# The relation-score table in three bf16 parts: six bf16 products for two fp32 ones

## The diff under test

The source table is kept in three bf16 parts instead of one fp32 table, in the way in which the destination table is already kept. `group` splits `s_out` by a second `split3` where it copied it, `keep` moves the three parts to `s_split` by a second ScalarE copy, `at_lo` becomes bf16, and each lookup half is the sum of three bf16 products, one for each part, accumulated in PSUM. The gather and its table in memory stay as they are.

```diff
-        def relation_project(x, wrel, rel_b, dsplit, xnm, s_table):
+        def relation_project(x, wrel, rel_b, dsplit, xnm, s_split):
...
+                s_rest = sb(done, "s_rest", [P, G * R16])
+                s_parts = sb(done, "s_parts", [P, 3 * G * R16], BF16)
+                s4 = s_split[:, :].rearrange("p (k w c) -> p k w c", k=3, c=R16)
...
                     link(dve.tensor_copy(xnm[:, bass.ds(g * (G * 2 * R16), G * 2 * R16)], nm_out[:, :]))
-                    link(dve.tensor_copy(s_table[:, bass.ds(g * (G * R16), G * R16)], s_out[:, :]))
+                    split3(dve, link, s_out, s_rest, s_parts)
 
                 def keep(act_e, g):
+                    act_e.copy(s4[:, :, bass.ds(g * G, G), :], s_parts[:, :].rearrange("p (k g c) -> p k g c", k=3, g=G))
                     return act_e.copy(d3[:, bass.ds(g * G, G), :, :],
...
-                at_lo = sb(done, "at_lo", [P, 2 * U * P])
+                at_lo = sb(done, "at_lo", [P, 2 * U * P], BF16)
...
                                     for half in range(2):
-                                        last_mm = pe.matmul(ps_f[:, b * 1024 + half * 512:b * 1024 + half * 512 + COLS // 2],
-                                                            at_lo4[:, k, u, :], s_table[:, half * (COLS // 2):(half + 1) * (COLS // 2)],
-                                                            start=True, stop=True)
+                                        for part in range(3):
+                                            at = part * COLS + half * (COLS // 2)
+                                            last_mm = pe.matmul(ps_f[:, b * 1024 + half * 512:b * 1024 + half * 512 + COLS // 2],
+                                                                at_lo4[:, k, u, :], s_split[:, at:at + COLS // 2],
+                                                                start=(part == 0), stop=(part == 2))
...
-                s_table = sb(scoring, "s_table", [P, NW * R16])
+                s_split = sb(scoring, "s_split", [P, 3 * NW * R16], BF16)
```

More of the change, by code:

```diff
@@ L1570, in stores, with relation_scores @@
                              grouped(s_out)[:, lo:hi, :])]
-                project(x, wrel, 4 * R16, lambda sp, sig: None, 0, stores, window, group, 6, keep=keep)
-        def relation_scores(dsplit, score, src_t, typed, src16_tiles, et16_e, pick, s_table):
+                project(x, wrel, 4 * R16, lambda sp, sig: None, 0, stores, window, group, 9, keep=keep)
+        def relation_scores(dsplit, score, src_t, typed, src16_tiles, et16_e, pick, s_split):
             done = ExitStack()
@@ L2052, in gnn_program @@
                                                *((t, masks_t[f]) for f, t in enumerate(masks))])
-                relation_project(x, wrel, rel_b, dsplit, xnm, s_table)
-                relation_scores(dsplit, score, src_t, typed, src16_tiles, et16_e, pick, s_table)
+                relation_project(x, wrel, rel_b, dsplit, xnm, s_split)
+                relation_scores(dsplit, score, src_t, typed, src16_tiles, et16_e, pick, s_split)
             edge_softmax(score, R16, masks, src_t, et16_t)
```

## The computation

```python
S_src = node_emb @ ws_src.T            # [6250, 16]
S_dst = node_emb @ ws_dst.T            # [6250, 16]
s_rel = jnp.sum(edge_embeddings * ws_rel, axis=-1) + b_s
score = S_src[src, etype] + S_dst[dst, etype] + s_rel[etype]
seg = dst * r + etype
# softmax of score over each seg, weighted sums of node_emb[dst], attention over the 16 relations
```

## Where the time went without the edit

| | us |
|---|---|
| median of 3 runs | 7359.98 |
| the runs | 7355.11 to 7368.92 |
| the profiled execution | 7371.93 |
| its span, first to last instruction | 7370.2 |
| TensorE busy | 3474.0 (47%) |
| VectorE busy | 3804.0 (52%) |
| GpSimd busy | 3629.7 (49%) |
| ScalarE busy | 1977.3 (27%) |
| lookups on TensorE (L1720), busy | 565.7 |
| `found` on VectorE (L1777), busy | 360.3 |
| ScalarE's sums of them (L1693), busy | 301.6 |
| gather of single scores (L1646), busy | 420.3 |

### Profiler output for the unedited kernel

The page is one execution under the profiler, slowest core; times in us unless marked ns, Lnnn a source line. Parts: engine busy times, 40 slices in busy tenths (PEclk is TensorE's granted clock), DMA queues, the critical chain, the costliest instruction groups (busy, mean ns, idle before and its releaser), DMA issues. The chain is left out here.

```text
span 7370.2 us, 103466 instructions
## 1 busy us (share of the span) xinstructions
PE 3474.0 (47%) x21149; PEld 2739.6 (37%) x21150; DVE 3804.0 (52%) x8853; ACT 1977.3 (27%) x5226; POOL 3629.7 (49%) x3965
## 2 busy tenths in 40 slices
PE   3466665663555555535788822243232234232332
PEld 1355655551444444424444412232232233222232
DVE  5555555556555555557677779822232222232333
ACT  1345444441555455533344410110000001000001
POOL 1455555541555555511566502246666654666664
PEclk8777777786666666667899965576566557666655
DMA  3444444443333333311211100021111112111111
GB/s 118 125 142 143 143 140 135 141 123 111 104 101 103 102 103 102 103 64 34 61 55 55 50 5 0 7 96 43 44 43 44 44 50 90 42 44 44 44 44 49
DMA packets 371162, 569.61 MB, mean 77 GB/s; under 512 B 86858, under 2 KB 247772, under 8 KB 370524
## 3 DMA queue, kind: packets, MB, share of 16 engines
q0 software_dynamic: 140272, 311.94, 14.7%
q1 hardware_dynamic: 230764, 256.45, 10.6%
HBM read 509.24 MB, written 58.86 MB: 77 GB/s over the span
## 5 line engine op out<-in xcount | busy, mean ns | idle before, releaser
L682 POOL DMA_INDIRECT ring<-kv_table,idx x1568 | 1496.7, 955 | 1235.5 <-issue 817.8
L1992 POOL DMA_INDIRECT rows_in<-rel_table,idx x1568 | 1486.7, 948 | 845.4 <-issue 477.7
L1192 PE MATMUL ps_s<-rows_in,onehot 128*128 x3520 | 722.5, 391 | 1674.9 <-SPq L2008 1445.3
L1192 PEld LDWEIGHTS ps_s<-rows_in,onehot 128*128 128x128 f32 x3520 | 675.9, 295 | 1721.5 <-issue 1720.1
L1219 DVE TENSOR_TENSOR acc<-acc,ps_s 128x128 f32 x880 | 251.3, 286 | 1507.8 <-PE ps_s L1192 1488.9
L811 PE MATMUL ps_s<-pv,lent 128*128 128x136 f32 x3520 | 821.0, 387 | 109.6 <-DVE acc L870 109.3
L811 PEld LDWEIGHTS ps_s<-pv,lent 128*128 128x128 f32 x3520 | 705.5, 280 | 148.0 <-DVE acc L870 136.1
L887 DVE TENSOR_TENSOR key<-ps_q,key 128x528 f32<-128x528 f32 x440 | 305.7, 707 | 802.8 <-ACT pv L767 561.8
L1201 DVE TENSOR_SCALAR onehot<-iota_row,dloc_e,ewn_e 128x128 f32<-128x128 f32 x1772 | 544.2, 357 | 191.2 <-issue 151.3
L1720 PE MATMUL ps_f<-s_table,at_lo 128*128 128x392 f32 x1408 | 565.7, 549 | 97.2 <-DVE found L1777 89.5
L766 ACT COPY key<-ring 128x256 f32 x880 | 352.9, 401 | 938.9 <-POOLq L676 566.4
(11 more groups left out here) (316 smaller groups left out, 4692.2 us busy)
## 6 DMA issues: line engine op xcount, KB each, us to landing
dl_row<-dloc_slots SPq DMA_DIRECT2D x132, 640.0 KB, 3.8
eb<-in_edge_attr SPq DMA_DIRECT2D x440, 128.0 KB
ring<-kv_table,idx POOLq DMA_INDIRECT x1568
rows_in<-rel_table,idx POOLq DMA_INDIRECT x1568
flags<-flag_rows SPq DMA_DIRECT2D x88, 168.0 KB
rel_table<-y_out SPq DMA_DIRECT2D x14, 1024.0 KB, 4.3
lo_row<-lo_rows SPq DMA_DIRECT2D x44, 256.0 KB, 4.1
rel_table<-y_out SPq DMA_DIRECT2D x14, 768.0 KB, 3.5
```

Of the source, the lines that this page charges most:

```text
L682: pool.indirect_dma_start(ring3[:, s % (2 * RING), :], None, kv_table, bass.IndirectOffsetOnAxis(ap=idx[:, s:s + 1], axis=0))\
L1192: last_mm = pe.matmul(to, one(n, j), ring_rows(places[m], j), start=(j == 0), stop=(j == 1))
L1992: pool.indirect_dma_start(rows3[:, t, :], None, table, bass.IndirectOffsetOnAxis(ap=idx[:, t:t + 1], axis=0))\
```

## A guess before measuring

The relation-score lookup loop was taken to end its stage, 63.5 us after the gather. Products and one-hot 69 us, minus 18 for half-clock spells, minus 1 for the table: 50 us less, 7310, range 7291 to 7340.

## On the chip

Change in run time: -0.71%.

The changed kernel took 7310.1 us (median of four runs, 7304.25 to 7317.95) where the kernel before took 7363.0 in the runs beside it: a ratio of 0.9929, with a 95% interval of 0.9912 to 0.9947. It is faster, by 53 us or 0.7%. The profiled execution has a span of 7312.5 us against 7370.2, 58 us less.

The account below looks back on a forecast made before the run.

Parts of the forecast that it names:

- The products: TensorE's lookup: six bf16 products of 0.165 us, 0.99 us in all, replace four fp32 records taking 1.32 us.
- the rival of the shown loads: TensorE's lookups: six one-hot loads no longer hidden, no gain or a loss, 7394, or about 7355 if partly hidden; chance 0.06.
- that of bf16 that streams less well: Lookup products at 0.20 to 0.22 us each: weak gain of 15 to 32 us, 7328 to 7345; chance 0.08.
- From 1.91 to 1.58: Time in us from TensorE's start of a lookup to VectorE's `found` on it, shortened by 0.33.
- the ring: Two PSUM halves passed between TensorE and VectorE, two lookups per turn, three turns per chunk: 3.09 us falls to 2.76.
- The one-hot: VectorE's `at_lo` between chunks, written in bf16: 0.748 us falls to 0.48, 0.27 less per chunk.
- The spells: Lookup loop: stretches with TensorE at 1.2 GHz, 1.39 us each when visible; 0 to 36 us more, 18 taken.
- The loop's clock: TensorE's granted clock over the lookup loop, 0.92 before, expected between 0.75 and 0.9.
- The rival of the half clock that stays: TensorE rests at 1.2 GHz in the lookup loop and alone sets the pace: +97 us, 7457; chance 0.06.
- The table: Projection's second split: hidden in six groups; in the last, loop and gather start 1.2 us later.
- The end of the stage: Before TensorE turns the scores: loop still ends last, near 4238, gather near 4226; 50 us less.
- The rival's price: Gather on POOL ends the stage instead of the lookup loop: gain 62 us, time 7298; chance 0.25.

Follow-up runs that it names:

- the repeat: The changed kernel itself, unaltered, measured a second time beside the kernel before: 7356.75 us, ratio 0.9937 to the kernel before.
- eight products: Changed kernel with each half's first product issued twice, the first result overwritten, so eight bf16 products per lookup instead of six: ratio 0.9997 to the kernel before.
- two parts: Changed kernel without the third table part's products, so four bf16 products per lookup instead of six: ratio 0.9951 to the kernel before.
- small loads: Changed kernel with SyncE's two bulk loads per chunk cut to 128 columns each, the rest zero: ratio 0.9900 to the kernel before.
- longer buffers: Gather buffers three times as long (CT 72 instead of 24): changed kernel 0.9914 and, again, 0.9906; kernel before 1.0001; ratios to the kernel before.
- short gather: Gather does 6 of its 9 rounds, the other scores zero: changed kernel 0.9928, kernel before 1.0005, as ratios to the kernel before.

## Review

### Why the prediction came out right, point by point

**The products.** 0.165 us for a bf16 product of 392 columns is what the rows show: twelve in 2.15 us with 0.33 for the last, (2.15 - 0.33) / 11 = 0.165. The loads, 0.097, stay hidden, on the same 128 rows throughout, so the rival of the shown loads falls, and so does that of bf16 that streams less well. The rule of the Trainium skill that spoke for shown loads ("TensorE: Matmul & The Clock Gate", section "The mechanism") is not borne out here either.

**From 1.91 to 1.58** was mis-sized: TensorE's start at 3754.57 to `found` at 3756.07 is 1.50, the ring 2.69 instead of 2.76. The gap at a pair's start that I left out of the 0.34 (0.07) is in the 1.91 with fp32 and is not there with bf16, where the twelve products start evenly. TensorE in the kernel before, the pair that starts at 3711.76 without its first record:

```profile
3712.17 2.47 PE L1720 MATMUL ps_f<-s_table,at_lo 128*128 128x392 f32 x7
```

The second record starts 0.41 after the first, the others (2.47 - 0.49) / 6 = 0.33 apart. From the first to the eighth `found` it is 9.07 instead of 9.28, so 1.51 us per chunk instead of 1.30, 9 us in all. Eight bf16 products keep that 0.07 as well, 3.02 against 3.09.

**The one-hot.** 0.482 instead of 0.748, as taken from the line through the two other sizes (0.48). The period without a spell fell by 16.66 - 14.86 = 1.80 where 1.57 was forecast.

**The spells** are the step that failed most. I took 18 us more of them. The mean period of 15.60 is 0.7 over one without a spell (14.86 to 14.97), 30 us in all against 25: 5 more, and 9 more in the repeat, whose mean is 15.70. That there would be more was right: counted on VectorE's timeline, 14 of 43 periods were over half a us longer than one without a spell before, 23 after, 25 in the repeat. Their price was not: 30 / 23 = 1.3 us each on average, where it had been 25 / 14 = 1.8 and I took 1.39 for every new one. The one shown above cost 15.90 - 14.86 = 1.04. It may be that TensorE's longer rest before a pair (0.54 instead of 0.22) hides more of a spell; no run separates that.

The loop's clock was 0.91 where I expected 0.75 to 0.9; in the repeat it was 0.89:

```profile
3545.00:4231.00 686.00, 503.90 (x2961) 258.49 (x2960) 526.25 (x608) 333.90 (x703) 414.81 (x453) 0.89 0.18 54
```

The order is as argued, less full clock with fewer columns: 0.92 with fp32 and with eight products, 0.84 with two parts. But eight products stream fp32's columns and yet show more spells (21 of 43), so the number of visible spells does not follow from the columns alone; what does set it stays open. The rival of the half clock that stays did not come: with a mean of 0.91 the loop ran at full clock for most of its time.

**The table.** Measured on the last group, from the first split instruction to the next block's first:

```profile
3513.98 0.22 DVE L507 CAST parts<-d_out 128x112 bf16<-128x112 f32 x1
...
3517.90 0.07 DVE L1738 MEMSET score<- 128x16 f32 x1 [1.28 <-PEq L406]
```

In the kernel before:

```profile
3515.16 0.22 DVE L507 CAST parts<-d_out 128x112 bf16<-128x112 f32 x1
...
3517.94 0.07 DVE L1732 MEMSET score<- 128x16 f32 x1 [0.90 <-PEq L406]
```

3.92 us after, 2.78 before. That is 1.14 more, against 1.2 forecast.

**The end of the stage.** So the loop gave 74 us instead of 50 and was done before the gather, which the prediction had put 12 us ahead of it. The rival's price was 63.5 - 1.2 = 62; the gather took 712.3 instead of 705.7, and the turn came 57 earlier. I had argued that its waits come from the same 44 chunks of loads and would not grow. With small loads 92.2 of 124.1 us of them stayed, so most do not come from the size of those loads. And the gather moved: 712.3 and 708.9 in the changed kernel, 736 when the loop ran faster still. In each of the three pairs (buffers as they were, longer buffers, short gather) it took longer beside the changed kernel's faster loop, by 3 to 33 us; but it took 710.4 with eight products too, where the loop is slow, so whether the loop slows it is not shown. The forecast of 50 and the measured 53 agree by luck: the loop's two errors (9 and 13 us, on the same side) were cut off by a cap lying near the forecast. The likeliest case named was not the one that happened; the mechanism that did, the gather as the cap, had been priced as a rival with a chance of 0.25.

**What stays open.** Why the gather took 736 us with two parts is not settled: it is one execution, the waits for landings were 144.7 us instead of 113.4, and the loads of the chunks follow each other faster there, but that was not separated.

### What to carry to other kernels

When two engines work towards one join, price both ends and not only the one that is late: a gain on the late one is worth no more than the time by which it ends after the other, and the next gain lies on the other side. Here three times longer gather buffers do nothing for the kernel before and gain on top of the change. In these rows an fp32 product streams for two records of 0.33 us and a bf16 product of the same columns for 0.165, so three bf16 parts take three quarters of fp32's time on TensorE; that shows in the kernel's time only where TensorE's share of a ring is on the path. And a releaser named in a profile is the signal that came last, so read in the program which value the wait asks for before you call an engine the bound.

### What the runs showed of the hardware that I had not expected

- ScalarE was said to be far from the bound; it is close behind it. By its rows (a sum of 0.95 with 0.20 between two) a pair of sums takes at least 2.30 us, an estimate; the ring is 2.69 in the changed kernel and 2.36 with four products in a lookup.
- The first fp32 product after an idle time starts its second record later than the usual 0.33 (0.41); a row of bf16 products has no such gap (0.165 throughout), worth 0.07 us per start.
- The gather's pace is not fixed: 660 to 736 us for the same 432 gathers. The bulk loads account for about 25 us of it; three times longer buffers took off 45 us in the kernel before and 16 to 32 in the changed one.
